# Attention heads: row maxima turned in one transpose, spread by GpSimd, and new orders on VectorE, ScalarE and TensorE

**Trace summary.** How to read it: one execution, slowest core, us unless ns; L and a number is a source line. 1 busy time by engine, 2 the same in 40 slices (tenths; PEclk the granted TensorE clock), 3 DMA queues, 4 the chain that set the end, 5 groups by cost and what they waited for, 6 DMA issues and landing times.

```text
span 913.1 us, 19073 instructions
## 1 busy us (share of the span) xinstructions
PE 893.2 (98%) x6877; PEld 819.2 (90%) x6877; DVE 684.3 (75%) x1090; ACT 629.5 (69%) x1097; POOL 487.4 (53%) x330
## 2 busy tenths in 40 slices
PE   8999999999999999999999999999999999999997
PEld 7998888888887899999999999987789999899997
DVE  6457676668546578888888888986978888887754
ACT  5524434575435678888888889886678787887862
POOL 0220000135344897686877868773276667376663
PEclk9999999999999999999999999999999999999999
DMA  8565775777754898656556565556143343224221
GB/s 334 211 240 193 294 276 226 285 274 307 273 190 122 228 314 249 207 185 187 181 180 211 183 187 178 181 189 228 50 139 137 140 164 113 93 94 183 93 93 47
DMA packets 80792, 174.83 MB, mean 191 GB/s; under 512 B 7728, under 2 KB 57680, under 8 KB 78160
## 3 DMA queue, kind: packets, MB, share of 16 engines
q1 hardware_dynamic: 80016, 173.63, 55.1%
q10 hardware_dynamic: 704, 0.23, 0.1%
HBM read 161.51 MB, written 11.53 MB: 190 GB/s over the span
## 4 chain that ended last, share of the span: by engine, by line
PE 84%; DVE 6%; ACT 4%; DMA 3%; issue 2%; SPq 0%; DVEq 0%; POOL 0%; ACTq 0%
PE bank L51 21%; PE bank L53 20%; PE bank L52 20%; PE bank L1427 3%; PE bank L1456 3%; PE bank L1457 3%; PE bank L579 3%; PE bank L1861 2%; PE bank L2148 2%; PE bank L1472 2%; DMA ring<-in_L_xattn_Wq_dram 1%; PE bank L1439 1%; PE bank L337 1%; DVE runmax L2439 1%; PE bank L1107 1%
## 5 line engine op out<-in xcount | busy, mean ns | idle before, releaser
L1038 POOL TENSOR_TENSOR wl<-ring,wh 128x1024 fp32r<-128x1024 f32 x68 | 162.1, 2410 | 0.0
L51 PE MATMUL bank<-act_all,W_all 128*128 128x256 f32 (+1 forms) x512 | 153.6, 300 | 1.4 <-POOL W_all L2389 1.0
L51 PE MATMUL bank<-act_all,wh 128*128 128x256 f32 x512 | 146.0, 285 | 0.8 <-DVE qq L1667 0.8
L52 PE MATMUL bank<-act_all,wh 128*128 128x256 f32 x512 | 144.1, 281 | 0.0
L53 PE MATMUL bank<-act_all,wl 128*128 128x256 f32 x512 | 143.6, 281 | 0.0
L53 PE MATMUL bank<-act_all,W_all 128*128 128x256 f32 (+1 forms) x512 | 143.6, 280 | 0.0
L543 POOL TENSOR_TENSOR xa_WT_l<-ring,xa_WT_h 128x1024 fp32r<-128x1024 f32 x16 | 43.7, 2750 | 172.9 <-ACT xa_WT_h L538 163.1
L2389 POOL TENSOR_TENSOR W_all<-rnd,W_all 128x512 fp32r<-128x512 f32 x72 | 92.3, 1293 | 56.5 <-ACT W_all L2274 51.3
L1674 DVE TENSOR_TENSOR pl<-bank,ph 128x512 f16<-128x512 f32 x128 | 88.1, 688 | 42.2 <-ACT ph L1603 38.0
L1035 POOL CAST wh<-ring 128x1024 fp32r<-128x1024 f32 x68 | 69.2, 1047 | 66.9 <-PE bank L53 64.7
L51 PEld LDWEIGHTS bank<-act_all,W_all 128*128 128x128 f32 x512 | 96.6, 189 | 2.6 <-POOL W_all L2389 1.6
(11 more groups left out here) (279 smaller groups left out, 2605.9 us busy)
## 6 DMA issues: line engine op xcount, KB each, us to landing
ring<-in_ctx_dram SPq DMA_DIRECT2D x16, 2048.0 KB, 7.8
ring<-in_L_attn_Wq_rope_dram SPq DMA_DIRECT2D x32, 1024.0 KB, 6.5
ring<-in_L_ffn_W_dram SPq DMA_DIRECT2D x14, 2048.0 KB, 7.6
panel<-in_L_ffn_W_dram SPq DMA_DIRECT2D x48, 512.0 KB, 4.2
w1p<-in_L_ffn_W_dram SPq DMA_DIRECT2D x16, 512.0 KB, 4.2
ring<-in_L_xattn_Wq_dram SPq DMA_DIRECT2D x2, 2048.0 KB, 11.8
ring<-in_L_xattn_Wk_dram SPq DMA_DIRECT2D x2, 2048.0 KB, 7.8
ring<-in_L_attn_Wo_dram SPq DMA_DIRECT2D x4, 1024.0 KB, 5.6
```

The costliest lines, as they stand in the source:

```text
L51: pe.matmul(out, lh, rh, start=start, stop=False, skip_group_check=True)
L52: pe.matmul(out, lh, rl, start=False, stop=False, skip_group_check=True)
L1038: pool.tensor_tensor(half_of(l, i), half_of(r, i), f32(half_of(h, i)), ALU.subtract).then_inc(w_lo, 1)
```

**Timings so far.**

| what | value |
| --- | --- |
| median of 3 runs | 913.81 us |
| the profiled execution's own time | 915.0 us |
| its span | 913.1 us |
| TensorE matmul busy | 893.2 us (98%) |
| VectorE busy | 684.3 us (75%) |
| ScalarE busy | 629.5 us (69%) |
| GpSimd busy | 487.4 us (53%) |
| granted TensorE clock | 0.998 |

**Reference program.**

```python
x = x + cross_attention(layernorm(x), ctx_4096, Wq, bq, Wk, bk)       # x: 1 x 256 x 1024
# second part: 128 heads of 8 + 64 dimensions over 256 queries and 256 keys
c_q, c_kv = y @ Wq_down, y @ Wkv_down                                 # y = layernorm(x)
q_c, k_c, v_c = (c_q @ Wq_up), (c_kv @ Wk_up), (c_kv @ Wv_up)         # 8 a head
q_r, k_r = y @ Wq_rope, y @ Wk_rope                                   # 64 a head; k_r shared by the heads
scores = (q_c k_c^T + q_r k_r^T) / sqrt(72)
x = x + (softmax(scores) @ v_c) @ Wo
x = x + linear8bit(linear8bit(layernorm(x), W1, b1), W2, b2)
```

**Patch.** The two `nmax` buffers become slices of one 128 x 128 tile that also holds the bias rows of the last part. They are laid out so that one transpose, of 36 columns, gives the rows of both query tiles, at partitions 0 to 3 and 32 to 35. From group 1 on ScalarE writes these as two pieces of 4 x 128 into a small tile `mrow` and does so ahead of the exponent of head 3; GpSimd spreads `mrow` over the four heads in `qmix`, between the high and low parts of its weight split. `scores_k` of head 0 stands one step earlier, in front of the first two products of the second pair. On VectorE the maxima of head 0 are taken at the end of the iteration before, the staging of the outputs stands ahead of the low part of head 2, the low queries of head 0 stand ahead of the low part of head 1, and the maximum of a W1 block moves to the head of even iterations. Some conversions of the heads' outputs for Wo move to other iterations. Three semaphores of the first part are made one (not shown).

```diff
@@ -94,7 +94,8 @@
         ident = sb(top, "ident", [P, P])
         zero = sb(top, "zero", [P, HALF], F32R)
         bqc, bkc, b2c = (sb(top, n, [P, KT]) for n in ("bqc", "bkc", "b2c"))
-        b1rows = sb(top, "b1rows", [NF, P])
+        rows_of_b1 = sb(top, "rows_of_b1", [P, P])
+        b1rows = rows_of_b1[0:NF, :]
         b1c = sb(top, "b1c", [P, NF])
         stats = sb(top, "stats", [P, QT, 2, 6])
         mv = sb(top, "mv", [P, QT, 2])
...
@@ -979,7 +980,7 @@
             qrope, qmix = ([q[:, i, :, :] for q in qq] for i in range(2))
 
 
-            nmax = [sb(ml, f"nmax{i}", [P, QT, GROUP]) for i in range(2)]
+            nmax = [rows_of_b1[:, 64 * i:64 * (i + 1)].rearrange("p (t h) -> p t h", t=QT) for i in range(2)]
 
             def value_part(kt, half, i):
                 n = NHEADS // 2
...
@@ -1027,12 +1028,14 @@
             def half_of(tile, half):
                 return tile[:, 4 * half:4 * half + 4, :]
 
-            def split_w(pool, g):
+            def split_w(pool, g, between=None):
 
                 landed(pool, g % 2, USE_ROPE + g // 2)
                 h, l, r = wh[g % 2], wl[g % 2], rope_raw(g % 2)
                 for i in range(2):
                     pool.tensor_copy(half_of(h, i), half_of(r, i)).then_inc(w_hi, 1)
+                if between is not None:
+                    between()
                 for i in range(2):
                     pool.wait_ge(w_hi, g * 2 + i + 1)
                     pool.tensor_tensor(half_of(l, i), half_of(r, i), f32(half_of(h, i)), ALU.subtract).then_inc(w_lo, 1)
...
@@ -1188,6 +1191,7 @@
             q_ready, q_hi, q_cp, q_lo = sem("q_ready"), sem("q_hi"), sem("q_cp"), sem("q_lo")
             mix_ready = [sem(f"mix_ready{b}") for b in range(QBUF)]
             mx_ready, nm_ready, nt_ready, m_row = sem("mx_ready"), sem("nm_ready"), sem("nt_ready"), sem("m_row")
+            m_small = sem("m_small")
             st_ready, ex_ready, p_hi, p_lo = sem("st_ready"), sem("ex_ready"), sem("p_hi"), sem("p_lo")
             val_mid, val_ready, pv_ready = sem("val_mid"), sem("val_ready"), sem("pv_ready")
             o_staged, o_norm = sem("o_staged"), sem("o_norm")
...
@@ -1249,8 +1253,8 @@
                 eng.tensor_tensor(oT[:, tile, :], oT[:, tile, :], rsum[:, :], ALU.mult).then_inc(o_norm, 1)
 
             OT_PARTS = ((0, 1), (2, 3), (4, 5), (6,), (7,))
-            OT_AT = {24: 0, 26: 1, 30: 2}
-            OT_LOW_AT = {26: 0, 27: 1, 28: 2, 30: 3}
+            OT_AT = {16: 0, 23: 1, 30: 2}
+            OT_LOW_AT = {19: 0, 23: 1, 27: 2, 28: 3}
             ADD_AT, INVERT_AT, NORMALISE_AT = ({4 * t + first: t for t in range(6)} for first in (8, 9, 10))
             LAST = NG // 4 - 1
 
...
@@ -1299,6 +1303,7 @@
                 for buffers, p in ((wh, "h"), (wl, "l")):
                     buffers.append(sb(hd, f"w{p}1", [P, KT, GC], F32R))
                 w1p = sb(hd, "w1p", [P, D])
+                mrow = sb(hd, "mrow", [P, T])
                 LATE = IN_Q + NCTX
                 ph, pl = ([sb(hd, f"p{n}{i}", [P, GROUP, QT, T], F16) for i in range(2)] for n in "hl")
                 pv_parts = [sb(hd, "pv_parts", [P, 4, T]), rows_q]
...
@@ -1433,11 +1438,12 @@
                         if not valid(g):
                             return
                         pe.wait_ge(nm_ready, (g + 1) * GROUP)
-                        if g:
-                            pe.wait_ge(m_row, g)
-                        for t in range(QT):
-                            last = pe.transpose(bank[2][0:GROUP, t * P:(t + 1) * P], nmax[g % 2][:, t, :], ident[:, :])
-                        last.then_inc(nt_ready, 1)
+                        if g == 1:
+                            pe.wait_ge(m_row, 1)
+                        elif g:
+                            pe.wait_ge(m_small, (g - 1) * QT)
+                        both = rows_of_b1[:, 64 * (g % 2):64 * (g % 2) + 32 + GROUP]
+                        pe.transpose(bank[2][0:32 + GROUP, 0:P], both, ident[:, :]).then_inc(nt_ready, 1)
 
                     def scores_k(g, h):
 
...
@@ -1496,7 +1502,7 @@
                             pe.wait_ge(q_lo, NG * GROUP)
                         elif first == 0:
                             pe.wait_ge(nm_ready, NG * GROUP)
-                            pe.wait_ge(m_row, NG)
+                            pe.wait_ge(m_small, (NG - 1) * QT)
                         for s in range(first, end):
                             wo_product(s // 2, q, s % 2)
 
...
@@ -1506,8 +1512,8 @@
                         scores_q(g + 1, 0)
                         scores_q(g + 1, 1)
                         rope_q(g + 2, 0, 4)
+                        scores_k(g, 0)
                         rope_q(g + 2, 1, 0)
-                        scores_k(g, 0)
                         scores_k(g, 1)
                         rope_q(g + 2, 0, 6)
                         scores_q(g + 1, 2)
...
@@ -1580,9 +1586,17 @@
                         if not valid(g):
                             return
                         act.wait_ge(nt_ready, g + 1)
-                        act.activation(qmix[g % QBUF][96:100, :, :],
-                                       bank[2][0:GROUP, 0:T].unsqueeze(1).to_broadcast([GROUP, GROUP, T]), ACT.Copy,
-                                       bias=SHIFT / RSQRT).then_inc(m_row, 1)
+                        if g == 0:
+                            for t in range(QT):
+                                last = act.activation(qmix[0][96:100, :, t * P:(t + 1) * P],
+                                                      bank[2][32 * t:32 * t + GROUP, 0:P].unsqueeze(1).to_broadcast([GROUP, GROUP, P]),
+                                                      ACT.Copy, bias=SHIFT / RSQRT)
+                            last.then_inc(m_row, 1)
+                            return
+                        act.wait_ge(m_row, g)
+                        for t in range(QT):
+                            act.activation(mrow[96:100, t * P:(t + 1) * P], bank[2][32 * t:32 * t + GROUP, 0:P],
+                                           ACT.Copy, bias=SHIFT / RSQRT).then_inc(m_small, 1)
 
                     def exps(g, h):
 
...
@@ -1623,14 +1637,11 @@
                             high_wo(4)
                         exps(g, 2)
                         high_p(g, 2)
-                        if g == NG - 2:
-                            max_rows(g + 1)
+                        max_rows(g + 1)
                         exps(g, 3)
                         high_p(g, 3)
                         if g == NG - 2:
                             high_wo(5)
-                        else:
-                            max_rows(g + 1)
                         if g in OT_AT:
                             ot_high(act, OT_AT[g])
                     for k in (6, 7):
...
@@ -1638,7 +1649,7 @@
                     store_outputs(act, NG - 1)
                     ot_high(act, 3)
                     load_outputs(act, NG - 1, range(2, GROUP))
-                    act.wait_ge(q1_chain, 2)
+                    act.wait_ge(q1_chain, 3)
                     act.wait_ge(w1_first, 16)
                     for j in range(2):
                         scale_w1(act, 0, j)
...
@@ -1656,13 +1667,13 @@
                             dve.tensor_reduce(nmax[g % 2][:, :, h:h + 1], bank[3 + h % 2][:, :].rearrange("p (t k) -> p t k", t=QT),
                                               axis=AX.X, op=ALU.max, negate=True).then_inc(nm_ready, 1)
 
-                    def low_q(g, pair):
+                    def low_q(g, pair, which=(0, 1)):
 
                         if not valid(g):
                             return
-                        dve.wait_ge(q_hi, g * GROUP + 2 * (pair + 1))
-                        for s in range(2):
+                        for s in which:
                             h = 2 * pair + s
+                            dve.wait_ge(q_hi, g * GROUP + h + 1)
                             own, other = slice(s * ROPE, (s + 1) * ROPE), slice((1 - s) * ROPE, (2 - s) * ROPE)
                             dve.tensor_tensor(qrope[g % QBUF][other, h, :], bank[pair][own, 0:T], f32(qrope[g % QBUF][own, h, :]),
                                               ALU.subtract).then_inc(q_lo, 1)
...
@@ -1679,9 +1690,11 @@
                         dve.tensor_reduce(am1[:, n:n + 1], w1p[:, :], axis=AX.X, op=ALU.max,
                                           apply_absolute_value=True).then_inc(w1_max, 1)
 
+                    link(dve.memset(rows_of_b1[:, :], 0.0))
                     for g in range(FIRST, NG):
-                        maxima(g + 1, 0)
                         maxima(g + 1, 1)
+                        if g % 2 == 0 and g >= 0 and LATE + g // 2 < NF:
+                            maximum_w1(LATE + g // 2)
                         if g in INVERT_AT:
                             invert_sums(dve, INVERT_AT[g])
                         if g in OT_LOW_AT:
...
@@ -1689,19 +1702,19 @@
                         low_p(g, 0)
                         maxima(g + 1, 2)
```

(38 more changed lines are left out.)

**Effect.** New time over old: 1.0069, so slower.

The changed kernel takes 920.67 us (median of 6 runs, 918.85 to 922.97), beside 913.69 us for the kernel before in the same rounds. The ratio on record is 1.0069, with a 95% interval of 1.0053 to 1.0085 (the two medians as they stand give 1.0076): about 6 to 7 us slower, where 911.0 us was forecast.

What follows compares the result with a forecast made beforehand. TensorE was taken to bound the kernel in the middle of the heads. Over 30 groups, a 0.04 us wait less 0.12 us for the transpose gave -2.4 us, so 911.0 us, range 906.5 to 917.5.

Steps and rivals of the forecast that it cites:

- What bounds the kernel: Middle of the heads: TensorE, busy 40.00 of 40 us, sets the time; work taken from other engines gives nothing back.
- The transpose that falls away: TensorE, each group: one of two transposes of the maxima goes, saving 0.12 us (0.07 to 0.19), 3.6 us over 30 groups.
- The wait for the spread rows: Second scores: TensorE asks at 437.6, rows stand at 437.5 to 437.8; wait 0 to 0.2 us a group, charged 0.04.
- The way to the other side: Costlier hand-overs, TensorE waits 0.35 us every group: adds 7 us, about 921 us; slower by over 0.5% given 0.19.
- VectorE's order and the moved conversions: Last iterations: the new order on VectorE and the moved conversions may save a few tenths.

**Why the prediction was wrong.**

**The main cause: TensorE now comes to the second scores of head 0 before GpSimd has spread the rows of maxima.** It waited once in each of 28 groups. In 27 of them the meeting cost 0.36 us: 0.26 us of standing still and 0.10 us because the second matmul after the wait starts 0.22 us behind the first and not 0.12. In the first group it stood still for 1.4 us. Two runs show it. With the scores of head 0 put back behind the second pair's first products, and all else of the change kept, the kernel took 912.77 us, a ratio of 0.9971 to the kernel before (0.9959 to 0.9983). With the scores left early and GpSimd spreading head 0's rows first, in 0.40 us in place of 1.04, it took 911.99 us, a ratio of 0.9967 (0.9949 to 0.9986). Both remove the wait from all but the first two groups, and both turn a loss of 0.69% into a gain of 0.3%. The second had help from elsewhere: about 1.6 us of its gain over the changed kernel comes from the last groups, where it is free of a delay on VectorE (below). The first has that delay in full and is still faster than the kernel before.

**What bounds the kernel: right.** The forecast said that TensorE, busy for all of the middle of the heads, sets the time, and that less work on the other engines gives nothing by itself. ScalarE's work in the 40 us from 410 to 450 us fell from 34.18 to 32.99 us, and the kernel became slower.

**The transpose that falls away: right, and about the size given.** It was to give 0.12 us a group. From the last group of value products to the second matmul behind the transpose it is 434.59 - 434.04 = 0.55 us before and 439.34 - 438.88 = 0.46 us after, so 0.09 us. With the scores put back, and so without the wait, a group takes 9.37 us where it took 9.48, which is 0.11 us, or 3 us over 28 groups.

**The wait for the spread rows: the right place, a wrong size, and this is the step that failed.** The forecast took six matmuls and the transpose off TensorE's old time and let ScalarE and then GpSimd write the rows. It found that TensorE would ask for the rows at 437.6 us, in the times of the old iteration, and that they would stand at 437.5 to 437.8; it called the wait 0 to 0.2 us and then charged 0.04, near the low end, as it held the earlier time of the rows for the likelier one. The products of the second pair end at 433.01 us (the start of their last matmul) before and at 437.86 us in the changed kernel's iteration. Moved by this difference of 4.85 us, ScalarE's pieces end at 436.55 us, as forecast, and GpSimd's end at 442.50 is 437.65, inside the range, with the matmul at 437.71. TensorE's own asking time of 442.30 is 437.45, 0.15 us earlier than forecast: six matmuls were put at the mean spacing of 0.105 us, which counts the products with the values too, four of which start within some 0.11 us, where these start 0.118 us apart, and 0.08 us came from that. The two hand-overs, from ScalarE to GpSimd and from GpSimd to TensorE, took 0.06 us each and had been put at nothing. The restart, 0.10 us, was left out too. So a meeting cost 0.36 us where 0.04 had been charged, against a saving forecast at 0.12, and the sign of the sum turned. The groups went from 9.48 to 9.66 us, 0.18 us more. That is less than 0.36 - 0.11: beside the transpose's 0.09 the stream of matmuls is about 0.05 us shorter behind the scores of head 3 (the first two products there start 0.12 us apart and not 0.17), and with the wait gone small delays come up elsewhere that it had hidden, 0.11 us at the scores of head 1 in the kernel that spreads head 0's rows first. What sets these 0.05 us was not looked for.

**The way to the other side: the path that came, for another reason.** The forecast's strongest other outcome was a wait of 0.35 us a group and about 921 us, because each hand-over costs more. A meeting cost 0.36 us and the kernel took 920.67, but that the time fits is in part luck, as only about 4.6 of the 7 us came from the even distances of the groups. The reason holds for the smaller part: the two hand-overs are 0.12 of the 0.36 us. The rest is TensorE's earlier asking time and the restart. With so little slack the earlier place on TensorE and the 1.04 us of one GpSimd instruction were enough, and with both hand-overs kept, but head 0's rows spread first, the wait went. The early place alone, made in the kernel before, cost 18.5 us (933.86 against 915.32 us): there ScalarE's rows are written behind the exponent and the high part of head 3. With the rest of the change, ScalarE's earlier writing and smaller pieces among it, most of that is won back (which part wins how much was not tried), but the early scores had nothing to win on TensorE, as it did not wait at their old place.

**VectorE's order and the moved conversions: a small gain and a small loss.** A few tenths were expected from them. From the start of the last second-score matmul to the end of the span the kernel before took 913.1 - 622.5 = 290.6 us and the changed one 919.9 - 630.9 = 289.0 us; the four kernels that hold the rest of the change, each profiled once, are at 288.1 to 289.0 there, and the two without it at 290.6, so some 2 us are won. But in iteration 28 one conversion on VectorE took 2.62 us, as it started just behind a long GpSimd subtraction, and TensorE then waited 0.57 and 0.79 us for late low parts of the probabilities. With this conversion moved ahead of the maximum of the W1 block it took 1.39 us, one wait of 0.36 us was left, and the kernel took 920.48 us, a ratio of 1.0058. So this is about 1 us of the loss; the ratio's interval (1.0040 to 1.0076) overlaps that of the changed kernel, and the size rests on the traces. Which of the moved pieces won the 2 us at the end was not tried.

The 6.8 us of the longer span can be followed along the 32 transposes of the maxima. The changed kernel is 1.3 us behind the kernel before at the first (321.68 against 320.39 us) and 3.05 us at the third. The first group's long wait lies between these two, yet both kernels without the steady wait lose about 1.0 us there as well. Over the next 26 groups it falls back by 4.6 us, 0.18 in each, to 7.6 us. The last groups, iteration 28 with them, add 0.9 us (622.55 against 613.98 us at the last transpose), and the rest of the kernel gives 1.8 us back.

**What to carry to other kernels.**

When an engine is never idle, asking for an input earlier saves that engine no time and can make it wait. First look at the time between the end of the writer and the start of the reader, add by how much the writer will end earlier, and move the reader by no more than that. Here the slack was 0.19 us and GpSimd ended 0.48 us before ScalarE's old end, 0.67 us together, but the reader came 0.87 us earlier, 0.71 of it for the step moved over. The 0.20 us too much and the hand-over of 0.06 are the 0.26 us lost. Where an engine is put into such a path, cut its work so that the part that the next reader needs comes first: here 256 of 1024 elements a partition were enough. And a sum whose two terms are nearly equal should carry the wait at the middle of its range or say why not, with the restart, and should take the spacing of matmuls from the rows of those matmuls, not from a mean over a stage.

**What the runs showed of the hardware.**

- TensorE paid for each wait for GpSimd a second time. After all 28 the first matmul is 0.38 to 0.39 us long and not 0.28, and the next starts 0.22 to 0.23 us behind it and not 0.12.
- GpSimd's cast took as long on 4 partitions as on 128: 1.04 us for 4 x 1024 and 1.04 us for 128 x 1024. Shorter ones took 0.83 us (4 x 768) and 0.40 us (4 x 256), so these lie near 0.2 us and 0.83 ns for each element of a partition.
- A VectorE subtraction with both operands in SBUF waited here for the GpSimd subtraction that had started before it. In the changed kernel it started 0.06 us behind GpSimd's second subtraction (599.59 and 599.53 us) and took 2.62 us, until 0.28 us after that one's end. With head 0's rows spread first it started 0.07 us ahead of it (593.04 and 593.11 us) and took 0.41 us, and GpSimd's took 2.61 us in place of 2.40. The Trainium skill, in SBUF — State Buffer, section Who interferes with whom, says that a VectorE instruction with two SBUF inputs contends with a GpSimd instruction that reads SBUF, and that the order of issue decides which of them blocks. These traces agree, with 2.62 us in one order and 0.41 us in the other.
- One transpose of 36 columns took 0.29 us and one of 4 columns 0.27. In the stream of matmuls the next one started 0.04 us behind the one of 36 and 0.14 us behind the first of the two of 4, so here the number of transposes counted and the columns turned hardly did.
